# Two late groups of the second feed-forward run their shared part beside the dispatch, and the sum is made at the end

## The chip, the cores and the metric

The kernel runs on one core of a Trainium2 chip. The metric is device time in microseconds (us) from the start to the end of one execution; lower is better. The engines are named as in the profile: PE (TensorE, matrix multiplies), DVE (VectorE), ACT (ScalarE), POOL (GpSimd) and SP (SyncE, which here only issues transfers).

## The reference

The input is x, 16 x 256 tokens of 128 float32 values (4096 tokens). A "macaron" layer is computed:

```
x = x + 0.5 * ffn(layernorm(x))
x = x + attn(layernorm(x))        # circular convolution, decayed causal scan, correlation
x = x + 0.5 * ffn(layernorm(x))   # the same weights again: "the second feed-forward"

ffn(z): idx = argmax(z @ router.T)               # one of 8 experts per token
        y   = (silu(z @ gate[idx].T) * (z @ up[idx].T)) @ down[idx].T
        ys  = (silu(z @ w_gate_s.T) * (z @ w_up_s.T)) @ w_down_s.T   # shared part, all tokens
        return y + ys
```

Hidden width is 256. Each token gets its own expert's part and the shared part.

## The kernel before, in words

The 4096 tokens are 32 tiles of 128, and four tiles make a group; there are G = 8 groups, k = 0 to 7. The program is written engine by engine; the order on each engine is the order of the source, and semaphores join the engines.

A feed-forward f (0 or 1) has two phases.

**Steps.** `front(f, k)` handles group k: PE computes the router's logits (L902), DVE chooses an expert per token (`choose`, L646 to L652), PE ranks the tokens inside their experts (L922 to L932), and DVE writes each token's destination row (`place_rows`, L661 to L665, semaphore `slotted`). Between these, PE runs the shared part of a group in three pieces: (k, 0) and (k, 1) are the two halves of gate and up (`gate_up`, L881), and (k, DOWN) is the product back to 128 columns (`down`, L889). ACT applies silu to each half (L484), DVE multiplies it by the up half (`mult`, L623), and after DOWN DVE adds half of the result to the residual x in place (`add_shared`, `add_half`, L591, semaphore `half_done`). `parts_at` and `parts_left` say which piece runs in which step: in the second feed-forward, step 6 runs (6, 0), (5, DOWN), (6, 1), step 7 runs (6, DOWN), (7, 0), and (7, 1), (7, DOWN) are left for after the steps. In the second feed-forward the steps also hold the attention of later groups, which is over by step 5.

POOL then sends each group's rows to a DRAM tensor `dispatched`, sorted by expert: `scatter` issues one indirect transfer per tile (L391). A row holds the normed token, its number, and (in the second feed-forward) its residual x. Before it sends group k of the second feed-forward, POOL waits until the shared part has been added to that residual (`half_done`, L387).

**Blocks.** When all rows have landed (SP's wait on `sent`, L336), SP loads 39 blocks of 128 sorted rows (L320). PE turns each (L947), multiplies by the expert's gate and up weights (L956) and by its down weights (L966); ACT and DVE copy weights, apply silu and multiply. In the second feed-forward DVE forms x + 0.5 y from the residual that came with the row (`evac_y`, L809), and POOL writes the rows to their tokens with an indirect transfer per block (L418): in the first feed-forward into the tensor `returned`, in the second straight into the output. PE starts the blocks' products only when `half_done` says that all shared parts are added (L975). Before the blocks DVE makes the table of blocks (`block_experts`, `tables`, L742 to L768, semaphore `table_ready`), and SP fills the ends of the expert regions with empty rows (L331), once the last group's counts are there (`pads_behind`, L729).

Between the two feed-forwards SP loads `returned` back in eight transfers of 256 KB (L346). At the end of the program SP waits for every block's last write, and the program is over.

Of the kernel before, what the change touches and what calls it, by code (L numbers as in the profile page):

```python
# [12 lines left out]
P = 128  # L13
# [29 lines left out]
BEHIND = 3  # L43
DUMMY = E * CAP
PADS = 4
EPS = 1e-05


# [36 lines left out]
def build(nc, x_in, gu_in, dn_in, router_in, bind_in, unbind_in, gate_in, decay_in, out):  # L85
# [3 lines left out]
                  for f, w in enumerate((ROW, WIDE))]  # L89
    returned = nc.dram_tensor("returned", [N, C], F32, kind="Internal")  # L90
    returned_tiles = returned[:, :].rearrange("(i p) c -> p i c", p=P)

    with ExitStack() as ctx:
        def sb(name, shape, dt=F32):
# [2 lines left out]
        def sem(name):  # L97
            return ctx.enter_context(nc.semaphore(name))
# [114 lines left out]
        tabs, table_ready = sem("tabs"), sem("table_ready")  # L213
        pad_sent = sem("pad_sent")
        back_in = [sem(f"back_in{k}") for k in range(G)]
        x1_done = sem("x1_done")
        scan_done, mixed = sem("scan_done"), sem("mixed")
        selfed, x2_done = sem("selfed"), sem("x2_done")
# [31 lines left out]
        def parts_at(f, k, i):  # L250

            if f == 0:
                return SHARED_PARTS[PER_STEP * (k - 1) + i:][:1] if 1 <= k < G else []
            if not valid(k):
                return []
            if k == G - 1:
                return [(k, 0)] if i else [(k - 1, DOWN)]
            return [(k, 1)] if i else [(k, 0), (k - 1, DOWN)][:2 if k else 1]

        def parts_left(f):  # L260

            return [(G - 1, HH - 1), (G - 1, DOWN)] if f else SHARED_PARTS[EARLY:LATE]

        def parts_done(last, down):

# [19 lines left out]
        @block.sync  # L285
        def _(sp):
            def load_x(i):
                lo, hi = X_LOADS[i]
                sp.dma_start(xres[:, lo * TPG:hi * TPG, :], x_dram[:, lo * TPG:hi * TPG, :]).then_inc(x_in[i], 16)

            load_x(0)
            load_x(1)
            sp.dma_start(routerT[:], router_in).then_inc(routes_in, 16)
            sp.dma_start(gu[:, SHARED, :], gu_in[:, SHARED, :]).then_inc(shared_in, 16)
            sp.dma_start(dn[:, SHARED, :, :], dn_in[:, SHARED, :, :]).then_inc(shared_in, 16)
            load_x(2)
            for key, hank in ((bind_in, hank_b), (unbind_in, hank_u)):
                windows = bass.AP(key.tensor, 0, [[1, P], [1, P]])
                sp.dma_start(hank[:], windows).then_inc(small_in, 16)
            sp.dma_start(gate[:], gate_in.partition_broadcast(P)).then_inc(small_in, 16)  # L300
            sp.dma_start(decay[:, 0:1], decay_in.partition_broadcast(P)).then_inc(small_in, 16)
            load_x(3)
            sp.dma_start(gu[:, 0:E, :], gu_in[:, 0:E, :]).then_inc(experts_in, 16)
            sp.dma_start(dn[:, 0:E, :, :], dn_in[:, 0:E, :, :]).then_inc(experts_in, 16)

            row_regs = [[sp.alloc_register(f"row{q}_{i}") for i in range(4)] for q in range(2)]

            def four_rows(table, i, most):

                regs = row_regs[i % 2]  # L310
                sp.reg_load(regs, table[0:1, 4 * i:4 * i + 4])
                return [sp.snap(reg, min_val=0, max_val=most) for reg in regs]

            def load_pair(f, q, rows):

                last = blocks_of(q)[-1]
                if last >= XR:
                    sp.wait_ge(blk_y, f * NB + last - XR + 1)
                for b in blocks_of(q):
                    sp.dma_start(xs[:, b % XR, 0:width(f)],  # L320
                                 dispatched[f][bass.ds(rows[b % 4], P), :]).then_inc(blk_in[b % XR], 16)

            sp.wait_ge(table_const, N_TABLE_CONST)
            for f in range(2):
                sp.wait_ge(pads_at, f + 1)
                if f == 0:
                    for w in range(2):
                        sp.dma_start(dispatched[w][DUMMY:DUMMY + P, :], pads[:, 0:width(w)]).then_inc(pad_sent, 16)
                for i in range(E // PADS):
                    for row in four_rows(pad_row, i, E * CAP - P):  # L330
                        sp.dma_start(dispatched[f][bass.ds(row, P), :], pads[:, 0:width(f)]).then_inc(pad_sent, 16)  # L331

                sp.wait_ge(table_ready, f + 1)
                rows_at = four_rows(tab_row, 0, DUMMY)
                sp.wait_ge(pad_sent, 16 * (E * (f + 1) + 2))
                sp.wait_ge(sent, 16 * NT * (f + 1))  # L336
                for q in range(NPAIR):
                    if q % 2 == 0 and q:
                        rows_at = four_rows(tab_row, q // 2, DUMMY)
                    load_pair(f, q, rows_at)  # L340

                for s in range(YR):
                    sp.wait_ge(blk_out[s], 16 * uses(s, YR) * (f + 1))
                if f == 0:
                    for k in range(G):
                        sp.dma_start(tiles(back, k),  # L346
                                     returned_tiles[:, k * TPG:(k + 1) * TPG, :]).then_inc(back_in[k], 16)


        @block.gpsimd  # L350
        def _(pool):
# [31 lines left out]
            def scatter(f, k):  # L383

                pool.wait_ge(slotted, f * G + k + 1)
                if f:
                    pool.wait_ge(half_done, f * G + k + 1)  # L387
                elif k == G - 2:
                    pool.wait_ge(logits, k + 2)
                for i in range(k * TPG, (k + 1) * TPG):  # L390
                    nc.gpsimd.indirect_dma_start(  # L391
                        dispatched[f][:, :], bass.IndirectOffsetOnAxis(slot[:, i:i + 1], 0),
                        rows[:, i, 0:width(f)], None, bounds_check=last_row).then_inc(sent, 16)
# [11 lines left out]
            def middle(k):  # L405
                if valid(k + 4):
                    rstd("a", k + 4, k + 4)
                if valid(k + 2):
                    rstd("f", G + k + 2, k + 2)
                if valid(k - 1):  # L410
                    scatter(1, k - 1)

            def experts(f):
                target = out_rows if f else returned[:, :]
                for b in range(NB):
                    pool.wait_ge(blk_tok, f * NPAIR + b // 2 + 1)
                    pool.wait_ge(blk_y, f * NB + b + 1)
# [36 lines left out]
        def _(act):  # L454
# [104 lines left out]
            steps(lambda k: front(1, k), 3)  # L559
            before_experts(1)  # L560
            experts(1)


        @block.vector
        def _(dve):
# [58 lines left out]

            def add_shared(n, k):
                dve.wait_ge(down_done, n + 1)
                add_half(k, by_tile(o_ps[:]), half_done)

            def choose(n, q, kind, m, k):

# [59 lines left out]
            def before_experts(f):  # L690
                left = parts_left(f)
                if f:
                    shared(f, *left[0])
                    block_experts()
                    shared(f, *left[1])
                    tables()
                    first_weights(f)
                else:
                    block_experts()
                    tables()  # L700
# [154 lines left out]
            steps(middle, 4)  # L855
            before_experts(1)
            experts(1)


        @block.tensor  # L860
# [191 lines left out]
```

## Time and profile before

| | |
|---|---|
| time, median of 3 runs | 307.25 us (306.79 to 308.59) |
| the profiled execution, its own time | 307.93 us |
| its span in the profile | 306.2 us |
| PE busy | 261.4 us, 85% |
| DVE busy | 184.4 us, 60% |
| POOL busy | 172.8 us, 56% |
| ACT busy | 160.6 us, 52% |

The span runs from the first to the last record of the engines; 1.73 us of the profiled execution's time lie around it. Busy shares are means over stages that have different limits. In the second feed-forward the steps end at about 222 us and the blocks' products run from 239 to 298 us.

### The profile page before, as it was taken

Reading aid. Unit: us, or ns where it says so; the run is one execution under the profiler, and the core shown is the slowest. Engines: PE = TensorE matmul, PEld = TensorE weight load, DVE = VectorE, ACT = ScalarE, POOL = GpSimd, SP = SyncE. Lnnn points to the kernel's source line nnn. Section 1 sums busy time; section 2 is a strip of 40 time slices with the busy share of each in tenths; the row PEclk is TensorE's granted clock in tenths of the full one; section 3 lists DMA queues with packets and bytes.
Section 4 is the critical chain, followed back from the end, with each engine's and each line's share of the span. In section 5 each row is a group of like instructions: output and inputs, shape, how many; then the busy total and the mean of one; then the engine's idle time right before and its main releaser. Section 6 shows DMA issues by size and latency. Waiting matters only on the chain.

```text
span 306.2 us, 6662 instructions
## 1 busy us (share of the span) xinstructions
PE 261.4 (85%) x1802; PEld 214.8 (70%) x1802; DVE 184.4 (60%) x752; ACT 160.6 (52%) x374; POOL 172.8 (56%) x223
## 2 busy tenths in 40 slices
PE   8799999839999999857598999999940899999980
PEld 2457676529999999636465666676620899999980
DVE  4745756733656656357999688784471265666650
ACT  2626462226777767217485766664112377767730
POOL 6457787710676676713443667565553047577673
PEclk9669999977999999996697999999995699999996
DMA  6961111423233221145000111121263735434110
GB/s 195 343 253 46 35 47 56 150 74 88 73 99 90 76 81 35 38 134 142 0 2 1 53 36 54 71 72 70 72 210 99 213 97 149 130 114 135 37 53 9
DMA packets 27060, 28.56 MB, mean 93 GB/s; under 512 B 4711, under 2 KB 23533, under 8 KB 26768
## 3 DMA queue, kind: packets, MB, share of 16 engines
q1 hardware_dynamic: 21968, 17.51, 19.7%
q0 software_dynamic: 5056, 10.63, 10.2%
q8 instruction: 15, 0.25, 0.4%
q14 instruction: 21, 0.17, 0.2%
HBM read 15.70 MB, written 13.34 MB: 95 GB/s over the span
## 4 chain that ended last, share of the span: by engine, by line
PE 53%; POOL 15%; issue 12%; DVE 9%; DMA 6%; ACT 3%; POOLq 0%; SPq 0%; DVEq 0%; ACTq 0%
PE bank L956 21%; PE bank L881 10%; POOL dispatched L391 9%; PE bank L966 9%; PE bank L889 5%; PE bank L947 3%; PE bank L908 2%; PE bank L902 2%; DVE scanned L603 2%; POOL returned L418 2%; POOL scale_f L376 2%; DMA dispatched<-rows,slot 2%; DVE st_f L575 1%; POOL out L418 1%; DMA xs<-dispatched 1%
## 5 line engine op out<-in xcount | busy, mean ns | idle before, releaser
L956 PE MATMUL bank<-xsT,wgu 128*128 128x128 f32 x624 | 86.0, 283 | 1.2 <-ACT xsT L530 1.2
L956 PEld LDWEIGHTS bank<-xsT,wgu 128*128 128x128 f32 x624 | 79.2, 199 | 1.8 <-issue 1.8
L391 POOL DMA_INDIRECT dispatched<-rows,slot x64 | 63.2, 987 | 30.5 <-issue 18.3
L881 PE MATMUL bank<-xnT,gu 128*128 128x512 f32 x128 | 65.8, 642 | 1.2 <-DVE hs L623 0.8
L800 DVE TENSOR_TENSOR eh<-eg,bank 128x256 f32<-128x256 f32 x78 | 32.9, 421 | 46.1 <-ACT eg L537 45.4
L418 POOL DMA_INDIRECT out<-ey,token x39 | 38.3, 981 | 30.7 <-DVE ey L809 19.9
L418 POOL DMA_INDIRECT returned<-ey,token x39 | 38.4, 985 | 30.4 <-DVE ey L813 18.2
L509 ACT ACTIVATE wgu<-gu 128x512 f32 x78 | 48.3, 624 | 9.7 <-DVE tab_row L768 6.3
L484 ACT ACTIVATE sg<-bank 128x512 f32<-128x512 f32 x32 | 19.0, 594 | 58.9 <-PE bank L881 58.8
L966 PE MATMUL bank<-wdn,eh 128*128 128x128 f32 x312 | 47.1, 275 | 0.8 <-DVE ey L809 0.4
L537 ACT ACTIVATE eg<-bank 128x256 f32<-128x256 f32 x78 | 30.0, 384 | 33.1 <-PE bank L956 32.0
L966 PEld LDWEIGHTS bank<-wdn,eh 128*128 128x128 f32 x312 | 40.8, 192 | 1.1 <-DVE eh L800 1.1
L889 PEld LDWEIGHTS bank<-dn,hs 128*128 128x128 f32 x256 | 32.3, 201 | 12.5 <-DVE hs L623 8.5
L889 PE MATMUL bank<-dn,hs 128*128 128x128 f32 x256 | 33.5, 287 | 5.9 <-DVE hs L623 5.9
L881 PEld LDWEIGHTS bank<-xnT,gu 128*128 128x128 f32 x128 | 23.5, 204 | 20.1 <-issue 20.1
L460 ACT ACTIVATE rows<-rows,shift_f,scale_f 128x128 f32<-128x128 f32 x64 | 26.3, 484 | 13.0 <-POOL shift_f L380 13.0
L947 PE MATMUL bank<-ident,xs 128*128 128x128 f32 x78 | 16.7, 291 | 14.5 <-DMA xs<-dispatched 14.5
L777 DVE COPY wdn<-dn 128x256 f32 x78 | 23.4, 302 | 5.7 <-issue 4.6
L623 DVE TENSOR_TENSOR hs<-sg,bank 128x512 f32<-128x512 f32 x32 | 21.8, 682 | 8.2 <-ACT sg L484 8.0
L376 POOL TENSOR_TENSOR scale_f<-var_f,minus_half 128x4 f32<-128x4 f32 (+1 forms) x14 | 15.6, 1115 | 13.5 <-DVE minus_mean_f L586 13.5
L902 PEld LDWEIGHTS bank<-routerT,xnT 128*128 128x128 f32 x128 | 16.8, 200 | 7.7 <-issue 3.9
L947 PEld LDWEIGHTS bank<-ident,xs 128*128 128x128 f32 x78 | 10.7, 151 | 15.4 <-issue 14.5
(99 smaller groups left out, 301.9 us busy)
## 6 DMA issues: line engine op xcount, KB each, us to landing
xs<-dispatched SPq DMA_DIRECT2D x39, 130.0 KB, 2.1
xs<-dispatched SPq DMA_DIRECT2D x39, 66.0 KB, 1.9
gu<-in_gu SPq DMA_DIRECT2D x1, 2048.0 KB, 11.3
back<-returned SPq DMA_DIRECT2D x8, 256.0 KB, 5.0
dispatched<-pads SPq DMA_DIRECT2D x9, 130.0 KB, 2.6
dn<-in_dn SPq DMA_DIRECT2D x1, 1024.0 KB, 12.3
dispatched<-rows,slot POOLq DMA_INDIRECT x64
returned<-ey,token POOLq DMA_INDIRECT x39, 2.3
```

Source lines behind the costliest of these rows:

```text
L391: nc.gpsimd.indirect_dma_start(dispatched[f][:, :], bass.IndirectOffsetOnAxis(slot[:, i:i + 1], 0), rows[:, i, 0:width(f)], None, bounds_c ...
L418: nc.gpsimd.indirect_dma_start(target, bass.IndirectOffsetOnAxis(token[:, b % TR:b % TR + 1], 0), ey[:, b % YR, :], None, bounds_check=las ...
L460: nc.scalar.activation(dst[:, at * TPG + t, 0:C], xres[:, i, :], ACT.Identity, bias=shift[kind][:, i:i + 1], scale=scale[kind][:, i:i + 1] ...
L509: nc.scalar.activation(wgu[:, b % GR, :], tile(gu, expert_of(digits[0], b)), ACT.Copy).then_inc(blk_wgu, 1)
L537: nc.scalar.activation(eg[:, b % GR, :], bank[4 + b % GR][:, 0:H], ACT.Silu).then_inc(blk_silu, 1)
L777: nc.vector.tensor_copy(wdn[:, b % WR, :], tile(dn[:].rearrange("p e h c -> p e (h c)"), expert_of(digits[0], b))).then_inc(blk_wdn, 1)
L800: nc.vector.tensor_tensor(eh[:, b % WR, :], eg[:, b % GR, :], bank[4 + b % GR][:, H:2 * H], ALU.mult).then_inc(blk_mul, 1)
L881: last = nc.tensor.matmul(ps[:], gu[:, SHARED, at:at + P], xnT[:, g, :], start=True, stop=True)
L889: last = nc.tensor.matmul(o_ps[:, t * C:(t + 1) * C], hs[:, n % 2, h, t * P:(t + 1) * P], dn[:, SHARED, h, :], start=(h == 0), stop=(h == ...
L947: last = nc.tensor.transpose(bank[q % 2][:, i * P:(i + 1) * P], xs[:, b % XR, 0:C], ident[:])
L956: last = nc.tensor.matmul(bank[4 + b % GR][:, c * P:(c + 1) * P], wgu[:, b % GR, c * P:(c + 1) * P], xsT[:, b // 2 % TURNS, b % 2, :], sta ...
L966: last = nc.tensor.matmul(bank[2 + b % 2][:, 0:C], eh[:, b % WR, h * P:(h + 1) * P], wdn[:, b % WR, h * C:(h + 1) * C], start=(h == 0), st ...
```

## The change

The last two groups, 6 and 7 (`BASED` = 6), are treated in another way in the second feed-forward. Their six shared pieces are taken out of steps 6 and 7 and run after the steps, while POOL still scatters. POOL no longer waits for their shared part, so their rows carry a residual without it. Half of the shared part is written to tiles of their own in `back` (free by then). The blocks write to an internal DRAM tensor `finished` instead of the output. When all blocks are written, SP loads the two groups' 1024 rows back (two transfers of 256 KB), DVE adds the shared part, ACT stores the sums to the output (two transfers of 256 KB), and SP copies the other 3072 rows (1.57 MB) from `finished` to the output with one transfer, in 96 runs of 16 KB. SP waits for these three before the program ends.

```diff
+RUN = 32
+BASED = G - 2
...
-            if k == G - 1:
-                return [(k, 0)] if i else [(k - 1, DOWN)]
+            if k > BASED:
+                return []
+            if k == BASED:
+                return [] if i else [(k - 1, DOWN)]
...
-            return [(G - 1, HH - 1), (G - 1, DOWN)] if f else SHARED_PARTS[EARLY:LATE]
+            return [(g, part) for g in range(BASED, G) for part in (0, 1, DOWN)] if f else SHARED_PARTS[EARLY:LATE]
...
+            for k in range(BASED, G):
+                sp.dma_start(tiles(back, k - BASED),
+                             finished_tiles[:, k * TPG:(k + 1) * TPG, :]).then_inc(late_in[k - BASED], 16)
+            whole = BASED * GC
+            sp.dma_start(out_rows[0:whole, :].rearrange("(a r) c -> a (r c)", r=RUN),
+                         finished[0:whole, :].rearrange("(a r) c -> a (r c)", r=RUN)).then_inc(stored, 16)
+            sp.wait_ge(stored, 16 * (1 + G - BASED))
...
-                if f:
+                if f and k < BASED:
                     pool.wait_ge(half_done, f * G + k + 1)
...
-                if valid(k - 1):
+                if 0 <= k - 1 < BASED:
                     scatter(1, k - 1)
+                if k == BASED:
+                    scatter(1, k)
...
-                target = out_rows if f else returned[:, :]
+                target = (finished if f else returned)[:, :]
...
+            for k in range(BASED, G):
+                act.wait_ge(late_sum, k - BASED + 1)
+                act.dma_start(out_tiles[:, k * TPG:(k + 1) * TPG, :], tiles(back, k)).then_inc(stored, 16)
...
             def add_shared(n, k):
                 dve.wait_ge(down_done, n + 1)
-                add_half(k, by_tile(o_ps[:]), half_done)
+                if n >= G + BASED:
+                    nc.vector.tensor_scalar(tiles(back, k), by_tile(o_ps[:]), 0.5, None, ALU.mult).then_inc(half_done,
+                                                                                                            1)
+                else:
+                    add_half(k, by_tile(o_ps[:]), half_done)
...
                 if f:
-                    shared(f, *left[0])
+                    for part in left[:2]:
+                        shared(f, *part)
                     block_experts()
-                    shared(f, *left[1])
+                    shared(f, *left[2])
                     tables()
+                    for part in left[3:-1]:
+                        shared(f, *part)
                     first_weights(f)
+                    shared(f, *left[-1])
...
+            for k in range(BASED, G):
+                dve.wait_ge(late_in[k - BASED], 16)
+                nc.vector.tensor_tensor(tiles(back, k), tiles(back, k), tiles(back, k - BASED),
+                                        ALU.add).then_inc(late_sum, 1)
```

## Rows read from the trace of the kernel before

**Rows 1.** The page: its first line, and the granted TensorE clock in 40 slices.

```profile
span 306.2 us, 6662 instructions
...
PEclk9669999977999999996697999999995699999996
```

**Rows 2.** Stretches: length, busy us of PE, PEld, DVE, ACT, POOL; clock, DMA share, GB/s.

```profile
227.00:237.50 10.50, 0.00 (x0) 0.00 (x0) 3.34 (x11) 1.67 (x3) 3.89 (x4) 0.60 0.40 131
237.50:243.00 5.50, 4.92 (x22) 4.42 (x23) 0.59 (x2) 1.15 (x3) 0.00 (x0) 0.52 0.79 213
243.00:296.00 53.00, 53.00 (x478) 53.00 (x477) 32.71 (x127) 38.46 (x92) 33.37 (x34) 1.00 0.37 109
```

**Rows 3.** The chain that ended last, ahead of the second blocks: start, us, what.

```profile
227.15 0.70 DVE rows L591
...
228.63 0.97 POOL dispatched L391
...
232.46 2.66 DMA dispatched<-rows,slot
235.32 2.11 DMA xs<-dispatched
```

**Rows 4.** PE in order of time, steps 6 and 7 and the first blocks.

```profile
210.25 1.96 PE L881 MATMUL bank<-xnT,gu 128*128 128x512 f32 x4
212.06 1.95 PE L889 MATMUL bank<-dn,hs 128*128 128x128 f32 x16
...
216.90 1.06 PE L902 MATMUL bank<-routerT,xnT 128*128 128x8 f32 x8 [0.60 <-ACT xnT L475]
...
221.57 1.96 PE L881 MATMUL bank<-xnT,gu 128*128 128x512 f32 x4
224.95 2.05 PE L889 MATMUL bank<-dn,hs 128*128 128x128 f32 x16 [1.41 <-DVE hs L623]
237.56 0.89 PE L947 MATMUL bank<-ident,xs 128*128 128x128 f32 x2 [10.56 <-DMA xs<-dispatched]
238.97 2.05 PE L956 MATMUL bank<-xsT,wgu 128*128 128x128 f32 x8 [0.52 <-ACT xsT L530]
...
241.24 1.79 PE L956 MATMUL bank<-xsT,wgu 128*128 128x128 f32 x8
...
243.09 1.06 PE L956 MATMUL bank<-xsT,wgu 128*128 128x128 f32 x8
```

**Rows 5.** DVE in order of time, steps 6 and 7 and the table.

```profile
214.04 0.69 DVE L591 SCALAR_TENSOR_TENSOR rows<-bank,rows 128x512 f32<-128x512 f32 x1 [0.47 <-PE bank L889]
...
219.12 0.23 DVE L652 TENSOR_REDUCE chosen<-chosen 128x8 bf16<-128x40 bf16 x1
...
221.99 0.19 DVE L665 TENSOR_REDUCE slot<-place 128x4 int32<-128x32 f32 x1
...
229.49 0.18 DVE L768 TENSOR_SCALAR tab_row<-blk_row 128x40 int32<-128x40 f32 x1
```

**Rows 6.** POOL in order of time: the first two scatters of group 5.

```profile
215.52 0.97 POOL L391 DMA_INDIRECT dispatched<-rows,slot  x1 [2.66 <-DVE rows L591]
216.80 0.97 POOL L391 DMA_INDIRECT dispatched<-rows,slot  x1 [0.30 <-issue]
```

**Rows 7.** The chain again: the first blocks' end with the load behind it, the program's end.

```profile
130.51 2.14 DMA returned<-ey,token
132.80 2.96 DMA back<-returned
...
301.44 0.97 POOL out L418
```

**Rows 8.** Stretches (columns as in rows 2): the weights' load, the loads of `back`.

```profile
14.00:19.00 5.00, 5.00 (x13) 2.96 (x12) 1.24 (x5) 0.60 (x1) 3.54 (x4) 0.50 0.98 404
134.00:141.00 7.00, 3.01 (x12) 2.29 (x11) 4.87 (x23) 1.94 (x5) 1.46 (x4) 0.71 1.03 283
```

**Rows 9.** PE in order of time: a gate-and-up piece at the low clock.

```profile
164.38 3.53 PE L881 MATMUL bank<-xnT,gu 128*128 128x512 f32 x4
```

More of the change, by code:

```diff
@@ L91, in build @@
     returned_tiles = returned[:, :].rearrange("(i p) c -> p i c", p=P)
+    finished = nc.dram_tensor("finished", [N, C], F32, kind="Internal")
+    finished_tiles = finished[:, :].rearrange("(i p) c -> p i c", p=P)
+    out_tiles = out.rearrange("b t c -> (b t) c").rearrange("(i p) c -> p i c", p=P)
     with ExitStack() as ctx:
@@ L215, in build @@
         back_in = [sem(f"back_in{k}") for k in range(G)]
+        late_in = [sem(f"late_in{k}") for k in range(G - BASED)]
+        late_sum, stored = sem("late_sum"), sem("stored")
         x1_done = sem("x1_done")
```

## Prediction

> **What bounds the kernel now.** I read the page first, then stretches of the second half, then the chain that ended last, then the engines one by one around the steps' end, and last the transfers. The blocks of the second feed-forward are bound by PE: it is busy in all of the 53.0 us from 243 to 296 us at full clock [rows 2]. So whatever starts the blocks earlier ends them earlier by as much; the 39 writes of POOL follow at their own pace and go with it.
>
> Ahead of the blocks PE stands still for 10.56 us, from 227.0 to 237.56 us [rows 4], and the granted clock falls to its lower level (1.2 of 2.4 GHz): the stretch has a mean of 0.60, the next one of 0.52 [rows 2], which is also the dip in the clock's row of the page [rows 1]. The chain says what fills the gap [rows 3]: DVE adds group 7's shared part (227.15), POOL issues four scatters (first 228.63, last 232.46), the last one lands 2.66 us later, SP loads the first sorted rows (235.32, 2.11 us), PE turns them at 237.56. The order to see there is: shared part of group 7, then its scatter, then the blocks. Only the first of these three is on PE.
>
> At the other end POOL issues its last write at 301.44 us [rows 7]. The program ends at 306.2 us [rows 1], 4.76 us later: landing, SP's wait, and the end of the program. In the first feed-forward the same handover shows its first part: last write at 130.51, SP's next load at 132.80, so 2.29 us [rows 7]. That leaves 4.76 - 2.29 = 2.47 us for the end itself, which the change does not touch.
>
> **What the change gains ahead of the blocks.** In step 6, (5, DOWN) takes the place of (6, 0): it starts at 210.25 instead of 212.06, 1.81 us earlier [rows 4]. Its add moves with it, from 214.04 to 212.23 [rows 5], and so does the first scatter of group 5, which waits for that add: from 215.52 to 213.71 [rows 6]. From there on nothing makes POOL wait. Group 6's slots come right after step 6's ranks, near 213.3. For group 7: (5, DOWN) done near 212.1, turning and ACT's copy of 0.6 us each, logits at 213.4 instead of 216.90; the choice ends 2.45 us behind the logits' start, as before (219.35 behind 216.90 [rows 4, 5]), at 215.85. The ranks then need not queue behind two shared pieces, and the slots are there near 216.7 instead of 222.18 [rows 5]. POOL reaches group 7 only after eight scatters, at 213.71 + 8 x 1.28 = 223.9 (1.28 us from start to start, rows 6). So POOL sets the pace: the last of the twelve scatters starts at 213.71 + 11 x 1.28 = 227.8 instead of 232.46 [rows 3]. **Gain: 4.7 us.** Landing and SP's load behind it stay at their durations. SP's eight stores of empty rows follow group 7's counts, which come over 5 us earlier, so they stay clear of this.
>
> The six shared pieces now need a cover. PE starts (6, 0) near 216.1 and (6, 1) 1.75 us later; DOWN starts 3.38 us behind the start of the piece ahead of it (221.57 to 224.95 [rows 4]), because ACT and DVE come between, and takes 2.05. That gives (6, 1) 217.85, (6, DOWN) 221.25, (7, 0) 223.1, (7, 1) 224.85, (7, DOWN) 228.25 to 230.3, its product on DVE done near 231.1. The blocks' first products could start at 238.97 - 4.7 = 234.3, so the pieces are covered with 3.2 us to spare and cost nothing. The table on DVE stands behind (6, 1)'s product as it stood behind (7, 1)'s: 8.1 us from that piece's start to the end of the table (221.57 to 229.67 [rows 4, 5]), so 226.0. SP wants it only near 230.6, when the scatters have landed. If the clock falls in the thin part of step 7, each gate-and-up piece takes 3.53 us instead of 1.96 [rows 4, 9]. A low stretch as long as the one behind the present gap, 237.5 to about 242.7, would cost 2.5 us, and the cover still holds.
>
> PE's idle time before the first turn shrinks from 10.56 us to 2.6 us or less. Whether the clock then stays up is open. At the low level the first two blocks' products took 2.05 and 1.79 us against 1.06 later, and the first two turns 0.89, about half of it too much [rows 4]: 0.99 + 0.73 + 0.45 = 2.2 us. From below it gives nothing, from above 2.2; I take half, 1.1. **Gain in all: 5.8 us (4.7 to 6.9).** DVE's and PE's instructions are otherwise as many and as long as before, a product in place of an add of the same 128 x 512.
>
> **What it costs at the end.** Let T be POOL's last write. SP waits for all writes and issues the first load at T + 2.29. A load of 256 KB from `returned` landed 2.96 us after its issue [rows 7]: T + 5.25. Behind it the 16 transfer engines have to move the second load, 0.26 MB, and the copy, 1.57 MB, and beside the copy the two stores, 0.52 MB, which are issued when DVE has added (0.69 us each). Loads of rows of 512 bytes ran at 283 GB/s with the engines full (DMA share 1.03), loads of runs of 16 KB at 404 GB/s (0.98) [rows 8]. The second load is then 0.93 us. No row shows a copy from DRAM to DRAM. From below: the rate of the long runs, 404 GB/s, 3.9 us. From above: each byte passes the DRAM twice, and at the rate of the short rows that is half of 283, 11.1 us. The copy's runs are of 16 KB, so the long runs are its nearest row, and I halve that rate for the two passes: 202 GB/s, 7.8 us. The Trainium skill, page "DMA: Bandwidth & Descriptors", section "Latency and other measured facts", gives 207 to 214 GB/s for copies of 128 x 16 KiB between DRAM tensors; no run here shows one yet, and by 210 GB/s it would be 7.5 us and the sum 313.7. The stores cost nothing if they run wholly beside the copy and 1.85 us (0.52 MB at 283 GB/s) if they only share its engines; I take half, 0.93.
>
> Sum: 5.25 + 0.93 + 7.8 + 0.93 = T + 14.9, where the program before was at T + 2.29: **12.6 us more** (7.8 to 16.8 with the ends). New waits: SP's for the three transfers, DVE's for the loads, ACT's for the sums. All stand behind the last block on their engines, and nothing is queued behind them but the end.
>
> Net: 12.6 - 5.8 = 6.8 us. The profiled execution, 307.93 us, is 0.68 above the median; it becomes 314.7, and the median 307.25 becomes **314.0 us**, 2.2% slower.
>
> **The rivals.** *The copy hides.* If the engines run the copy at 404 GB/s and the stores beside it, the end is at T + 5.25 + 0.93 + 3.9 = T + 10.1, hardly more than the late groups' own path (second load T + 6.2, add 0.7, a store of 2.96: T + 9.8). That is 7.8 us more: 309.3 at the gain of 5.8, 308.2 at 6.9. It is not slower by what can be told here once the gain passes 6.3, so if the clock also stays up. For it: the DMA share before was under half in the blocks [rows 2], and 404 GB/s is a real rate. Against it: 404 was one pass over the DRAM.
>
> *The transfers queue in full.* The copy at 142 GB/s and the stores' 1.85 us in full: T + 19.1, 16.8 us more, 318.2. For it: the loads of `back` alone filled the engines [rows 8]. The Trainium skill, page "DMA: Bandwidth & Descriptors", section "Issuing engines are not separate DMA queues", says that transfers from SP, ACT and POOL run on the same 16 engines, so that ACT's queue would win nothing; by that rule alone the stores cost 1.85 in my sum and it comes to 314.9. The full DMA share of the loads agrees as far as it goes.
>
> *The gain fails.* If the clock stays low through all six pieces, they take 4 x 1.6 + 2 x 1.8 = 10 us more, DVE is done at 241.1 and the blocks start 2.1 us later than before: 307.25 + 12.6 + 2.1 = 322. If the scatters did not start earlier at all, 319.9. The low stretches in the page's row are short [rows 1], so I hold this unlikely.
>
> *Faster* would need a gain above 9.3 us against the cheapest end; no row shows where it would come from, as POOL's twelve scatters alone allow 4.7.
>
> **How the numbers follow.** My forecast 0.62 (own range 311 to 317); the copy hides 0.15, of which 0.07 ends within 0.5%; in full 0.15; the gain fails 0.05; faster 0.03. 0.5% is 1.5 us, about what the spread of the runs before, 306.79 to 308.59, lets one tell. Faster 0.03, same 0.07, slower 0.90. The range takes in both copy rivals at the middle gain: 309 to 318.5.
>
> **What would show it.** Right: the last scatter of the second feed-forward starts 4 to 5 us earlier, PE runs six shared pieces while POOL scatters, the gap ahead of the blocks' first turn is under 4 us, POOL's last write comes 5 to 7 us earlier, and behind it there are 16 to 18 us instead of 4.76, most of it one transfer. Wrong: POOL waiting between groups 5, 6 and 7; PE's first blocks' products waiting for DVE's last shared product; a copy that lands within 6 us of its issue, or takes over 12.

## The result, and the profile after

| | before | changed |
|---|---|---|
| median, 10 runs each on the same chips | 307.67 us (304.76 to 308.59) | 311.16 us (309.49 to 312.13) |
| the profiled execution; its span | 307.93; 306.2 us | 310.42; 308.5 us |

The changed kernel is slower: ratio 1.0117, 95% interval 1.0083 to 1.0150, or 3.6 us (2.6 to 4.6). The forecast was 314.0 us, 6.8 us more. The direction came as forecast, and so did the two effects, an earlier start of the blocks and a longer end; the loss is half the size, because the end was priced too high. Medians are of all executions of a version, ratios of its fast ones alone (at most 1.5% above its fastest), and the profiled execution of e3 below is a slow one.

The page of the changed kernel, its first line and the clock's row:

```profile
span 308.5 us, 6668 instructions
...
PEclk9899999969999999977697999998699999999955
```

The low clock in front of the second blocks is shorter than in [rows 1] and lies earlier, from 214 to 221 us, under the shared pieces (6, 0) and (6, 1); the blocks themselves start at full clock. PE in order of time in the changed kernel, step 7, the six pieces and the first blocks:

```profile
212.17 1.06 PE L935 MATMUL bank<-routerT,xnT 128*128 128x8 f32 x8 [0.55 <-ACT xnT L493]
...
214.88 6.67 PE L914 MATMUL bank<-xnT,gu 128*128 128x512 f32 x8
222.96 2.05 PE L922 MATMUL bank<-dn,hs 128*128 128x128 f32 x16 [1.41 <-DVE hs L644]
224.84 3.60 PE L914 MATMUL bank<-xnT,gu 128*128 128x512 f32 x8
229.85 2.05 PE L922 MATMUL bank<-dn,hs 128*128 128x128 f32 x16 [1.41 <-DVE hs L644]
232.59 0.71 PE L980 MATMUL bank<-ident,xs 128*128 128x128 f32 x2 [0.69 <-DMA xs<-dispatched]
233.82 1.13 PE L989 MATMUL bank<-xsT,wgu 128*128 128x128 f32 x8 [0.52 <-ACT xsT L548]
```

POOL in order of time, the first scatter of group 5 and the last of group 7:

```profile
212.57 0.97 POOL L407 DMA_INDIRECT dispatched<-rows,slot  x1 [0.94 <-DVE slot L690]
...
226.86 0.97 POOL L407 DMA_INDIRECT dispatched<-rows,slot  x1 [0.30 <-issue]
```

To see here, against [rows 4] and [rows 6]: PE's gap of 10.56 us is 0.69 us. In this execution all of the second half runs 1.24 us earlier than in that of before, from ahead of the change (logits of group 6 at 208.10, before at 209.34). Taken off, group 5's scatter starts 1.7 us earlier, the last scatter (226.86 against 232.46) 4.4 us, and the blocks' first products run at full clock (1.13 us against 2.05). POOL's last write starts at 294.44 instead of 301.44: 7.0 us earlier, 5.8 of them by the change.

Then the end. The changed kernel in order of time, all engines, from the last write on (the queues' rows are transfers issued, with the time that the issue took):

```profile
294.44 0.97 POOL L436 DMA_INDIRECT finished<-ey,token  x1 [0.30 <-issue]
296.69 0.93 SPq L358 DMA_DIRECT2D back<-finished  x2
297.66 0.64 SPq L361 DMA_DIRECT2D out<-finished  x1
299.71 1.46 DVE L889 TENSOR_TENSOR back<-back 128x512 f32<-128x512 f32 x2 [8.40 <-DMA back<-finished]
300.43 5.43 ACTq L582 DMA_DIRECT2D out<-back  x2
```

And the same transfers in the list of issues: KB each, median us from issue to landing:

```profile
out<-finished SPq DMA_DIRECT2D x1, 1536.0 KB, 7.8
...
back<-finished SPq DMA_DIRECT2D x2, 256.0 KB, 3.2
out<-back ACTq DMA_DIRECT2D x2, 256.0 KB, 6.5
```

From the last write to the end there are 308.5 - 294.44 = 14.06 us, before 4.76: the end costs 9.3 us. The copy lands at 305.5, the stores after it, though a store of this size takes far less alone (below).

### The profile page after: what moved, and what is told of

It reads as the page before. It is cut to its first block, busy times and chain, and to the rows that moved or that the text cites. A ratio compares the mean times of both kernels' runs of the same rounds, so it can differ in the third digit from the quotient of the medians.

```text
span 308.5 us, 6668 instructions
## 1 busy us (share of the span) xinstructions
PE 260.1 (84%) x1802; PEld 212.3 (69%) x1802; DVE 186.0 (60%) x754; ACT 160.5 (52%) x374; POOL 173.1 (56%) x223
## 2 busy tenths in 40 slices
DMA packets 29220, 31.18 MB, mean 101 GB/s; under 512 B 4791, under 2 KB 25661, under 8 KB 28896
## 4 chain that ended last, share of the span: by engine, by line
PE 49%; POOL 17%; issue 12%; DVE 8%; DMA 7%; ACT 3%; SPq 0%; POOLq 0%; DVEq 0%; ACTq 0%
PE bank L989 20%; POOL dispatched L407 12%; PE bank L999 9%; PE bank L914 7%; PE bank L922 5%; PE bank L980 3%; PE bank L941 2%; DVE scanned L624 2%; POOL returned L436 2%; DMA dispatched<-rows,slot 2%; POOL scale_f L392 2%; PE bank L935 2%; DVE st_f L596 1%; DMA xs<-dispatched 1%; POOL finished L436 1%
## 5 line engine op out<-in xcount | busy, mean ns | idle before, releaser
L989 PE MATMUL bank<-xsT,wgu 128*128 128x128 f32 x624 | 84.2, 279 | 1.2 <-ACT xsT L548 1.2
L989 PEld LDWEIGHTS bank<-xsT,wgu 128*128 128x128 f32 x624 | 77.5, 195 | 1.6 <-issue 1.6
L914 PE MATMUL bank<-xnT,gu 128*128 128x512 f32 x128 | 66.6, 652 | 2.2 <-DVE hs L644 1.8
L436 POOL DMA_INDIRECT finished<-ey,token x39 | 38.3, 983 | 29.3 <-DVE ey L838 18.5
L502 ACT ACTIVATE sg<-bank 128x512 f32<-128x512 f32 x32 | 19.0, 594 | 60.6 <-PE bank L914 60.6
L922 PEld LDWEIGHTS bank<-dn,hs 128*128 128x128 f32 x256 | 32.2, 201 | 14.3 <-DVE hs L644 10.9
L914 PEld LDWEIGHTS bank<-xnT,gu 128*128 128x128 f32 x128 | 24.3, 208 | 23.2 <-issue 22.2
L935 PEld LDWEIGHTS bank<-routerT,xnT 128*128 128x128 f32 x128 | 16.1, 192 | 7.5 <-issue 3.7
L392 POOL TENSOR_TENSOR scale_a<-var_a,minus_half 128x4 f32<-128x4 f32 x8 | 8.2, 1020 | 21.5 <-DVE minus_mean_a L607 21.5
(101 smaller groups left out, 304.0 us busy)
## 6 DMA issues: line engine op xcount, KB each, us to landing
gu<-in_gu SPq DMA_DIRECT2D x1, 2048.0 KB, 11.1
```

What stands on the lines that cost most here:

```text
L392: nc.gpsimd.tensor_tensor(sc, var[kind][:, at], minus_half[:, 0:w], ALU.pow).then_inc(s, 1)
L436: nc.gpsimd.indirect_dma_start(target, bass.IndirectOffsetOnAxis(token[:, b % TR:b % TR + 1], 0), ey[:, b % YR, :], None, bounds_check=las ...
L914: last = nc.tensor.matmul(ps[:], gu[:, SHARED, at:at + P], xnT[:, g, :], start=True, stop=True)
L922: last = nc.tensor.matmul(o_ps[:, t * C:(t + 1) * C], hs[:, n % 2, h, t * P:(t + 1) * P], dn[:, SHARED, h, :], start=(h == 0), stop=(h == ...
L989: last = nc.tensor.matmul(bank[4 + b % GR][:, c * P:(c + 1) * P], wgu[:, b % GR, c * P:(c + 1) * P], xsT[:, b // 2 % TURNS, b % 2, :], sta ...
```

## The experiments

Each was run with the kernel before on the same chip; a ratio is to that, with its 95% interval. The diffs are shortened: "..." marks left-out lines, and further lines of the same kind may be missing at either end. e1 and e8 leave parts of the output out. "End" is the time from POOL's last write to the end of the span in the profiled execution.

| run | median us | ratio | end us |
|---|---|---|---|
| changed kernel | 311.16 | 1.0117 (1.0083 to 1.0150) | 14.1 |
| e1_ahead_alone | 301.86 | 0.9836 (0.9786 to 0.9886) | 4.7 |
| e2_end_alone | 316.29 | 1.0267 (1.0188 to 1.0345) | 14.4 |
| e3_no_copy | 306.48 | 0.9949 (0.9906 to 0.9992) | 10.0 |
| e4_fill_gap | 307.31 | 0.9978 (0.9938 to 1.0019) | 4.8 |
| e5_fill_long | 305.34 | 0.9926 (0.9890 to 0.9963) | 4.8 |
| e6_add_at_end | 308.69 | 1.0041 (1.0006 to 1.0077) | 11.1 |
| e7_blocks_add | 318.18 | 1.0327 (1.0286 to 1.0367) | 6.6 |
| e8_copy_only | 306.12 | 0.9878 (0.9827 to 0.9930) | 9.7 |
| e9_no_copy_filled | 306.95 | 0.9970 (0.9945 to 0.9995) | 10.7 |
| e10_short_runs | 311.31 | 1.0112 (1.0069 to 1.0154) | 15.2 |
| e11_two_queues | 306.84 | 0.9944 (0.9910 to 0.9978) | 10.7 |
| e12_row_packets | 310.93 | 1.0132 (1.0087 to 1.0177) | 14.3 |

The theory after the result: the gain is as worked out, and the end is cheaper than worked out. Rival 1: the gain was larger. Rival 2, for the end: ACT's stores, which land 6.5 us behind their issue, are slow by themselves.

### The two halves by themselves

e1_ahead_alone, the changed kernel without its end:

```diff
-                target = (finished if f else returned)[:, :]
+                target = out_rows if f else returned[:, :]
...
-            for k in range(BASED, G):
-                sp.dma_start(tiles(back, k - BASED),
-                             finished_tiles[:, k * TPG:(k + 1) * TPG, :]).then_inc(late_in[k - BASED], 16)
-            whole = BASED * GC
-            sp.dma_start(out_rows[0:whole, :].rearrange("(a r) c -> a (r c)", r=RUN),
-                         finished[0:whole, :].rearrange("(a r) c -> a (r c)", r=RUN)).then_inc(stored, 16)
-            sp.wait_ge(stored, 16 * (1 + G - BASED))
...
-            for k in range(BASED, G):
-                act.wait_ge(late_sum, k - BASED + 1)
-                act.dma_start(out_tiles[:, k * TPG:(k + 1) * TPG, :], tiles(back, k)).then_inc(stored, 16)
```

> The changed kernel without its end: the blocks write straight to the output, and the loads, sums, stores and the copy are left out (the shared part of groups 6 and 7 is missing from the output). It measures the gain ahead of the blocks alone. By the prediction's working 5.8 us less than the kernel before (4.7 without the clock, 6.9 with it in full), so about 301.9 us, with the end again 4.8 us behind POOL's last write. If the gain had been smaller than worked out and the end as long as predicted, it would be about 303 us or more. If the gain was larger than worked out (that would explain the small loss), 299 us.

Measured: 301.86 us, 5.0 us (1.64%) under the kernel before, with an interval of 3.5 to 6.6 us. The forecast of 5.8 is inside it; rival 1, which would have needed about 8, falls.

e2_end_alone, the kernel before with the end:

```diff
+            for k in range(BASED, G):
+                dve.wait_ge(late_in[k - BASED], 16)
+                nc.vector.tensor_copy(tiles(back, k), tiles(back, k - BASED)).then_inc(late_sum, 1)
...
-                target = out_rows if f else returned[:, :]
+                target = (finished if f else returned)[:, :]
```

> The kernel before, with the new end alone: shared parts in the steps as before, blocks write to the internal tensor, then the same two loads, one pass of DVE over each (a copy in place of the sum), two stores and the large copy. By the prediction the end costs 12.6 us: 320.3 us. By the reading of the changed kernel's trace (last write to end 14.1 us instead of 4.8) it costs 9.3 us: 317.0 us.

Measured: 316.29 us, 8.2 us (2.67%) more, with an interval of 5.8 to 10.6 us; in its trace the end is 9.6 us longer. So the end costs 8 to 10 us, not 12.6, also without the early order. The halves add up: -5.0 + 8.2 = 3.2 us, the whole change 3.6.

### The clock's term

e4_fill_gap and e5_fill_long, the kernel before with matmuls in PE's gap:

```diff
                 shared(1, g, part)
+            pe.wait_ge(mult_done, 2 * G * HH)
+            for _ in range(40):        # 53 in e5
+                nc.tensor.matmul(bank[7][:], warm[:, 0:P], warm[:], start=True, stop=True)
             experts(1)
```

> The kernel before, with 40 matmuls of 512 columns in PE's gap ahead of the second blocks (they write a bank that is free there). It measures the clock's term of the gain by itself. If the low clock at the blocks' start costs 2.2 us, as the rows of before give, the time is 305.5 us. If the blocks' pace does not hang on it, 307.7 us. If the matmuls delay the first turn, more than that.

Measured: 307.31 us. The matmuls ended 2.0 us ahead of the first turn, and the clock fell in spite of them, between the turns and the products (granted 1.00 until 238 us, 0.50 from 239 on). PE in order of time in e4:

```profile
226.54 8.80 PE L1015 MATMUL bank<-warm 128*128 128x512 bf16 x40
237.35 0.30 PE L947 MATMUL bank<-ident,xs 128*128 128x128 f32 x1 [2.02 <-DMA xs<-dispatched]
237.98 0.33 PE L947 MATMUL bank<-ident,xs 128*128 128x128 f32 x1 [0.32 <-DMA xs<-dispatched]
238.82 2.04 PE L956 MATMUL bank<-xsT,wgu 128*128 128x128 f32 x8 [0.52 <-ACT xsT L530]
```

The products still take 2.04 us, so this run decides nothing; e5 fills the rest.

> As e4, but with 53 matmuls in PE's gap, so that they end right ahead of the first turn (in e4 they ended 2 us earlier and the clock fell all the same). If the low clock at the blocks' start costs 2.2 us, the blocks start at full clock and the time is about 305 us. If the term is not there, 307.2 us.

Measured: 305.34 us, ratio 0.9926, so 2.3 us (1.1 to 3.4). PE in order of time in e5 (two of the 53 matmuls have no record):

```profile
227.44 11.39 PE L1015 MATMUL bank<-warm 128*128 128x512 bf16 x51
238.66 0.38 PE L947 MATMUL bank<-ident,xs 128*128 128x128 f32 x2
239.56 1.13 PE L956 MATMUL bank<-xsT,wgu 128*128 128x128 f32 x8 [0.52 <-issue]
```

The first turn comes 0.8 us later, behind the matmuls (3.04 us behind SP's load, before 2.24), and the products start at full clock. From the first turn to POOL's last write there are 61.5 us, in the kernel before 63.9: the clock's term is 2.35 us, and 2.2 had been read from three rows. From the first products to the last write the traces fall into two classes: 62.1 to 62.5 us where the blocks start at the low clock (before, e2, e3, e4), 60.6 where they start at full clock (the changed kernel and eight others; e7 is left out, as POOL sets its pace). Of the nine traces with the early order and no matmuls put in, eight start the blocks at full clock. The exception is e3, whose PE rests 1.00 us ahead of the first turn; in e6 it rests 1.39 us and the clock stays up. So the length of that rest alone does not decide it, and what does is not shown.

### What makes the end long

e3_no_copy: the changed kernel, blocks straight into the output, the two late groups loaded from there:

```diff
             for k in range(BASED, G):
                 sp.dma_start(tiles(back, k - BASED),
-                             finished_tiles[:, k * TPG:(k + 1) * TPG, :]).then_inc(late_in[k - BASED], 16)
-            whole = BASED * GC
-            sp.dma_start(out_rows[0:whole, :].rearrange("(a r) c -> a (r c)", r=RUN),
-                         finished[0:whole, :].rearrange("(a r) c -> a (r c)", r=RUN)).then_inc(stored, 16)
+                             out_tiles[:, k * TPG:(k + 1) * TPG, :]).then_inc(late_in[k - BASED], 16)
```

> The changed kernel without the large copy: the blocks write straight to the output, the two late groups are loaded from the output, summed and stored there. Theory A, the stores waited at the transfer engines behind the copy's long packets: without it the stores land about 3 us behind their issue instead of 6.5, the program ends about 10.6 us behind the last write, and the time is 307.7 us. Theory B, a store issued by ACT is slow by itself: they still take 6.5 us and the time stays near 311 us.

Measured: 306.48 us, end 10.0 us. The list of issues in e3:

```profile
back<-out SPq DMA_DIRECT2D x2, 256.0 KB, 3.2
out<-back ACTq DMA_DIRECT2D x2, 256.0 KB, 2.4
```

A store of ACT lands 2.4 us behind its issue where no copy is in front, against 6.5 with one: rival 2 falls. The profiled execution of e3 took 309.38 us, 2.9 more than the median. PE in order of time there shows the blocks starting at the low clock behind a gap of 1.0 us, 1.92 us against 1.13 in the changed kernel's trace:

```profile
233.89 0.30 PE L977 MATMUL bank<-ident,xs 128*128 128x128 f32 x1 [1.00 <-DMA xs<-dispatched]
...
235.31 1.92 PE L986 MATMUL bank<-xsT,wgu 128*128 128x128 f32 x8 [0.52 <-ACT xsT L545]
```

e8_copy_only: the copy without the late groups' loads, sums and stores:

```diff
-            for k in range(BASED, G):
-                sp.dma_start(tiles(back, k - BASED),
-                             finished_tiles[:, k * TPG:(k + 1) * TPG, :]).then_inc(late_in[k - BASED], 16)
...
-            sp.wait_ge(stored, 16 * (1 + G - BASED))
+            sp.wait_ge(stored, 16)
```

> The changed kernel with the copy of 3072 rows as its whole end: the late groups' loads, sums and stores are left out (their rows are missing from the output). By the prediction's rate, 202 GB/s, the copy alone lands 9.8 us behind its issue and the time is about 310 us. By the changed kernel's trace, where the copy's packets filled 6.2 us, it lands about 7.3 us behind its issue, and the time is 307.4 us. By the rate of the long runs alone, 404 GB/s, it lands within 6 us: 306 us.

Measured: 306.12 us, with executions from 302.75 to 309.09, so what follows rests on the trace: end 9.7 us; the copy lands 6.8 us behind its issue. Two rows of e8, the issue list and the stretch in which the copy's bytes move (DMA share, GB/s last):

```profile
out<-finished SPq DMA_DIRECT2D x1, 1536.0 KB, 6.8
```

```profile
298.50:303.50 5.00, 0.00 (x0) 0.00 (x0) 0.00 (x0) 0.00 (x0) 0.00 (x0) 0.50 0.87 315
```

That is 315 GB/s from DRAM to DRAM, where the prediction had halved 404 to 202. The end of this stretch is a choice, as the trace books each of the copy's large pieces at one moment (one half us of e8 shows 1376 GB/s); from 298.5 until the copy has landed at 304.0 there are 5.5 us, and so 286 GB/s. Beyond the old end of 4.8 us, the late groups' path alone (e3) adds 5.3 us and the copy alone 4.9; together, in the changed kernel, 9.3. The two hide almost nothing of each other. How the stores come to wait behind the copy was tried next.

e10_short_runs and e12_row_packets change the copy's pieces:

```diff
-RUN = 32
+RUN = 4                                     # e10
...
-            sp.dma_start(out_rows[0:whole, :].rearrange("(a r) c -> a (r c)", r=RUN),
-                         finished[0:whole, :].rearrange("(a r) c -> a (r c)", r=RUN)).then_inc(stored, 16)
+            sp.dma_start(out_rows[0:whole, :].rearrange("(r a) c -> a r c", r=RUN),      # e12
+                         finished[0:whole, :].rearrange("(r a) c -> a r c", r=RUN)).then_inc(stored, 16)
```

> The changed kernel with the copy in runs of 2 KB in place of 16 KB. If the stores waited because the copy's packets are long, their first bytes move about 1.3 us behind their issue and they land in 4 to 5 us instead of 6.5, while the copy lands later; the time then falls by up to 1 us, to 310.2. If the bytes alone count, what lands last lands as before and the time stays at 311.2. If shorter runs slow the copy itself, as runs of 512 bytes did against 16 KB in the loads, it rises to 312 or more.

Measured: 311.31 us. It tells nothing of the packets: their number stayed at 29220, as in the changed kernel. The run length in the program does not set them where the rows are neighbours. The stores landed 7.7 us behind their issue here, against 6.5 with the same packets in the changed kernel, which shows how much executions differ.

> The changed kernel with the copy's rows taken in an order (every 96th row side by side) in which no two rows that follow one another are neighbours in DRAM, so that it must move in 3072 pieces of 512 bytes; e10 had left the packets as they were, 29220 in the whole trace, as the changed kernel's. If the stores waited behind long packets, they now move about 1.3 us behind their issue and land in 4 to 5 us instead of 6.5; at 283 GB/s for all the bytes the copy lands last, about 13 us behind the last block write, and the time stays near 311. If a copy in short rows runs at half that rate, two passes over the DRAM, it takes 11 us and the time is 315 or more. If the stores wait as long as before, packets are not the reason.

Measured: 310.93 us. Now the number rose by 3040. As this copy moves in 3072 pieces, that of the changed kernel moved in 3072 - 3040 = 32, each of 48 KB and not of 16. The page of e12, its count of packets and the list of issues:

```profile
DMA packets 32260, 31.18 MB, mean 101 GB/s; under 512 B 4791, under 2 KB 28733, under 8 KB 31968
```

```profile
out<-finished SPq DMA_DIRECT2D x1, 1536.0 KB, 8.9
...
out<-back ACTq DMA_DIRECT2D x2, 256.0 KB, 6.8
```

The stores land 6.8 us behind their issue, as with long packets, so short packets did not let them through sooner, as I had thought. In both traces no packet of theirs moves for 3 us behind the first issue (issued at 300.43, none before 303.5; in e12 at 300.46, none before 304.0). Nor do short pieces halve the copy's rate. One thing does differ. The issue of the two stores on ACT, in the changed kernel and in e12 (shortest, median and longest in ns):

```profile
L582 ACTq DMA_DIRECT2D out<-back x2: 428/2544/4661, 300.4 to 301.2; - x2
```

```profile
L582 ACTq DMA_DIRECT2D out<-back x2: 379/403/427, 300.5 to 301.3; - x2
```

In the changed kernel ACT needs 4.66 us to issue the second store, until 305.9, when the copy has landed (305.5); in e12 it needs 0.4 us, the stores run beside the copy's end, and the copy lands later (8.9 us, not 7.8). The two ways take the same time. What is common to both runs is the stretch in which the end's 2.62 MB move: 9.7 us at 268 GB/s in the changed kernel, 10 us at 261 in e12.

```profile
297.90:307.60 9.70, 0.00 (x0) 0.00 (x0) 1.38 (x2) 0.00 (x0) 0.00 (x0) 0.50 0.85 268
```

```profile
297.90:307.90 10.00, 0.00 (x0) 0.00 (x0) 1.38 (x2) 0.00 (x0) 0.00 (x0) 0.50 0.90 261
```

These are the stretches of the changed kernel and of e12, with a mean DMA share near 0.9, so in both the end comes near what its bytes need. In the changed kernel it is not bound by bytes throughout: behind the copy's landing the stores move alone and the engines are half idle.

```profile
305.50:306.00 0.50, 0.00 (x0) 0.00 (x0) 0.00 (x0) 0.00 (x0) 0.00 (x0) 0.50 0.47 141
306.00:306.50 0.50, 0.00 (x0) 0.00 (x0) 0.00 (x0) 0.00 (x0) 0.00 (x0) 0.50 0.32 95
```

Why the stores wait for the earlier copy, and why the second one's issue is held, is left open.

### Other ways to the same order

e11_two_queues and e9_no_copy_filled shorten e3's end and keep its clock up:

```diff
+        def late(eng, k):        # SP: group 6, ACT: group 7
+            eng.dma_start(tiles(back, k - BASED), out_tiles[:, k * TPG:(k + 1) * TPG, :]).then_inc(late_in[k - BASED], 16)
+            eng.wait_ge(late_sum, k - BASED + 1)
+            eng.dma_start(out_tiles[:, k * TPG:(k + 1) * TPG, :], tiles(back, k)).then_inc(stored, 16)
...
+            for _ in range(8):        # e9 alone, ahead of the blocks
+                nc.tensor.matmul(bank[7][:], warm[:, 0:P], warm[:], start=True, stop=True)
```

> e3 with the end's transfers on two queues: SP loads and stores group 6, ACT group 7, each by itself. If issue and order on one queue cost at the end (0.45 us for each second load and store), the end is 0.8 us shorter than e3's: 305.7 us. If both only share the same 16 engines, it is e3's 306.5 us.

> e11 (below) with 8 matmuls of 512 columns ahead of the blocks' first turn, so that the clock does not fall in the short gap that is left. If the clock falls there in about half of the executions, as it did in e3's profile and not in e1's, this takes 1 us off e11: 304.7 us, the best so far. If the matmuls only delay the first turn, it is e11's time or more.

Measured: 306.84 and 306.95 us, no better than e3. In e11 the two loads, side by side on two queues, landed 3.7 and 4.0 us behind their issue, against 3.2 one behind the other in e3. In e9 the matmuls held PE, and the first turn with it, until 233.85. Its blocks start at full clock, but so do those of e11's trace without the matmuls (1.13 us each), so there was nothing to win.

e6_add_at_end: POOL adds the shared part to the output, in place of load, sum and store:

```diff
+            for s in range(YR):
+                pool.wait_ge(blk_out[s], 16 * uses(s, YR) * 2)
+            for k in range(BASED, G):
+                nc.gpsimd.dma_start(out_tiles[:, k * TPG:(k + 1) * TPG, :], tiles(back, k),
+                                    accum_op=ALU.add).then_inc(stored, 16)
```

> The changed kernel with blocks that write straight to the output and, at the end, two accumulating transfers issued by POOL that add the late groups' shared part to the output; no load, no sum on DVE, no store by ACT, no copy. If the end is a matter of how many transfers follow one another, one pass in place of two leaves about 8 us behind the last block write: 305.2 us. If an accumulating transfer takes as long as load, sum and store together, it stays at e3's 306.5 us or above.

Measured: 308.69 us, end 11.1 us. The two adding transfers took 1.6 us of POOL each and landed 5.0 us behind their issue; one pass costs as much as two plain ones.

e7_blocks_add: no residual in the rows, the blocks' writes add to what SP has stored before:

```diff
+            def store(k):
+                sp.wait_ge(half_done, G + k + 1)
+                sp.dma_start(out_tiles[:, k * TPG:(k + 1) * TPG, :], tiles(xres, k)).then_inc(stored, 16)
...
-                if f and k < BASED:
-                    pool.wait_ge(half_done, f * G + k + 1)
...
-                        oob_is_err=False).then_inc(blk_out[b % YR], 16)
+                        oob_is_err=False, **(dict(compute_op=ALU.add) if f else {})).then_inc(blk_out[b % YR], 16)
```

> Another way to the same early order, without an end: x plus the shared part of each group is stored to the output by SP as soon as it is there, the sorted rows carry no residual, and the blocks' indirect writes add half of the expert's part to the output. No scatter of the second feed-forward waits for a shared part. If the gain ahead of the blocks is all that matters, the time is that of e1, 301.9 us, or a little less as the rows are half as wide. If the adding writes land late enough to hold up the ring of result tiles or the end, it is above 303 us.

Measured: 318.18 us. The costliest groups of e7, POOL's writes with and without adding:

```profile
L439 POOL DMA_INDIRECT out<-ey,token x39 | 60.4, 1550 | 23.8 <-DVE ey L834 15.3
L439 POOL DMA_INDIRECT returned<-ey,token x39 | 38.3, 982 | 30.5 <-DVE ey L836 18.1
```

An adding write takes POOL 1.55 us instead of 0.98. Its 39 writes run from 238.4 to 308.9, 1.86 us from one to the next, where PE's blocks take 1.5 in the kernel before (39 between 239 and 298 us): POOL becomes the bound of the blocks.

Four versions with the whole output beat both kernels by less than 1%: e5 (before, with the gap filled; 0.9926), and e11, e3 and e9 (early order, late groups in the output; 0.9944, 0.9949, 0.9970). Their intervals overlap.

## Why the prediction was right and wrong

**The gain: right as a sum, in part by luck.** The last scatter was to start 4.7 us earlier and started 4.4 earlier; POOL ran its twelve scatters without a pause, as worked out, one of them taking 1.23 us. The last write was to come 5.8 us earlier and came 5.8 earlier, but by other terms. The blocks' first products started 3.9 us earlier (233.82 against 238.97, less 1.24), not 4.7, mostly because the landing took 0.6 us more. The clock gave 1.85 us behind them (60.62 us to the last write, before 62.47), where half of its term, 1.1, had been counted. The two misses cancel.

**The cover: right, with less to spare.** The clock did fall in the thin part of step 7, which the prediction had named: (6, 0) and (6, 1) took 6.67 us, not 3.6. (7, DOWN) ended at 231.9, only 0.69 us ahead of the first turn, where 2.6 or less had been reckoned.

**Landing: a small miss.** SP's first load came 3.46 us behind the last scatter (226.86 to 230.32), before 2.86. In e10 and e12, whose code is the same up to the copy, it took 2.66 and 2.76: it differs from one execution to the next, and the early order by itself does not lengthen it.

**The end: wrong in size.** The step that failed is "Sum: 5.25 + 0.93 + 7.8 + 0.93 = T + 14.9", and the 2.47 us behind it "which the change does not touch". Measured from T = 294.44: DVE starts at T + 5.27 and the second load is there at T + 6.0, as worked out. The copy lands 5.0 us later, not 7.8: halving the long runs' rate for the two passes priced this term too high, and the plain short-row rate of 283 GB/s [rows 8] would have given 5.6. The stores land about 2.3 us behind that, not 0.93; here the full price from above, 1.85, was nearer, though the engines were half idle for part of that time and the second store's issue was held. Together T + 13.4 in place of T + 14.9, and behind POOL's last write 14.06 us in all, where the prediction's own sign was 16 to 18.

The Trainium skill, page "DMA: Bandwidth & Descriptors", section "Latency and other measured facts", has 207 to 214 GB/s for copies of 128 x 16 KiB whose rows lie 512 KiB or more apart in DRAM. e8's copy of neighbouring rows moved 286 to 315 GB/s, and the measurement decides. The same page, section "Issuing engines are not separate DMA queues", says that transfers from several engines interleave on the same 16 engines and that a second issuing engine wins little; e11 agrees on the last, with 0.9944 against e3's 0.9949. The interleaving came late here: in e12 the stores' first packets moved more than 3 us behind their issue.

The other half of the miss is the end itself. Before, it was not SP that came last. The kernel before, records of the program's end, start in us last:

```profile
L93 POOLq DRAIN  x1: 6737/6737/6737, 298.9 to 298.9; - x1
L93 SPq COMPARE_BRANCH  x1: 42/42/42, 303.7 to 303.7; - x1
```

The changed kernel:

```profile
L98 POOLq DRAIN  x1: 6753/6753/6753, 291.9 to 291.9; - x1
...
L98 SPq COMPARE_BRANCH  x1: 42/42/42, 307.8 to 307.8; - x1
```

SP was done waiting at 303.7 and POOL's drain ran until 298.9 + 6.74 = 305.6, 0.6 us ahead of the end of the span. In the changed kernel the drain ends at 298.7, under the new transfers, and the end comes 0.7 us behind SP. The other traces agree: where POOL's drain is last (before, e1, e4 to e7) the span ends 0.2 to 0.6 us behind it, in the rest 0.4 to 0.8 us behind SP's last wait. So 1.8 us of the old end were cover for the new one: 2.47 - 0.7. With 1.5 for the transfers that is the 3.3 us between 12.6 and 9.3.

**The rivals.** The copy's rate (286 to 315 GB/s) came out between the forecast's 202 and the 404 of "the copy hides"; for the stores "the transfers queue in full" was nearer; the time fell between the first and the forecast. The gain did not fail.

## What to carry to other kernels

Work that is put behind the last write is paid nearly in full: here two parts that add 5.3 and 4.9 us alone added 9.3 together. Price the transfers behind one another at a rate that the trace shows with full engines (283 GB/s would have given the copy 5.6 us where 5.0 were measured), and ask which of them could have been written in place from the start. Look at what ended the program before, as a drain or a wait that runs anyway hides part of a new end. A gap of an idle PE ahead of a PE-bound stage can have a price in clock beside its length (2.35 us here), and filling the gap alone can give much of it back (e5: 2.3 us, interval 1.1 to 3.4).

## What the runs showed of the hardware

- POOL's drain at the program's end runs 3.2 us beyond the end of its last indirect write (305.6 against 302.4 in the kernel before); in e7, behind adding writes, 4.9 us (315.3 against 310.4).
- An indirect write of 128 rows of 512 bytes that adds takes POOL 1.55 us, one that does not 0.98.
- A copy of 1.57 MB from DRAM to DRAM moved 286 to 315 GB/s alone (e8). With the late groups' loads and stores about it, in pieces of 512 bytes, all together moved 261 (e12).
- The first of two stores that ACT issued behind a large copy of SP moved its first packet 3 us or more behind its issue, with pieces of 48 KB (the changed kernel) and of 512 bytes (e12). With the large pieces the second store's issue itself took 4.66 us, with the small ones 0.43.
- The run length written in the program did not change the packets of a copy of neighbouring rows (29220 with 2 KB and with 16 KB); they were 32 pieces of 48 KB.
- The granted clock fell to 0.50 behind a rest of 2.0 us and two short turns although PE had been busy for 8.8 us ahead of it (e4). It fell behind a rest of 1.00 us (e3) and stayed at 1.00 behind rests of 0.69 us (the changed kernel), 1.36 (e1) and 1.39 (e6).
